# A later place for ScalarE's product, and all first-half taps of the last strips on TensorE

**Trace summary.** The page is one execution under the profiler, slowest core; times in us unless marked ns, Lnnn a source line. Parts: engine busy times, 40 slices in busy tenths (PEclk is TensorE's granted clock), DMA queues, the critical chain, the costliest instruction groups (busy, mean ns, idle before and its releaser), DMA issues.

```text
span 1003.5 us, 18586 instructions; the slowest of 8 cores (999.5 to 1003.5 us)
## 1 busy us (share of the span) xinstructions
PE 910.1 (91%) x6766; PEld 527.8 (53%) x6766; DVE 852.9 (85%) x762; ACT 688.9 (69%) x1018; POOL 723.0 (72%) x379
## 2 busy tenths in 40 slices
PE   0889999999999999999999999999999999999974
PEld 0246555555555555555555555555565555655531
DVE  0564898888889889888988988889999999999998
ACT  3736877777677776777767677776767676766652
POOL 0001678878887877887788787788788878888772
PEclk9999999999999999999999999999999999999996
DMA  9909468777777877566666666456556666575671
GB/s 200 208 2 205 113 142 179 172 156 159 158 152 161 191 164 163 134 154 141 140 152 143 144 147 149 116 131 145 123 133 139 141 137 155 129 167 132 144 167 41
DMA packets 123549, 146.22 MB, mean 146 GB/s; under 512 B 16500, under 2 KB 98628, under 8 KB 123460
## 3 DMA queue, kind: packets, MB, share of 16 engines
q1 hardware_dynamic: 123460, 145.04, 65.2%
HBM read 25.96 MB, written 16.78 MB: 43 GB/s over the span
## 4 chain that ended last, share of the span: by engine, by line
PE 72%; ACT 10%; issue 9%; DVE 6%; SPq 2%; DMA 1%; ACTq 0%; DVEq 0%
PE sums L670 21%; PE fresh L661 20%; PE mixed_h L652 13%; DVE sums L835 5%; PE side L639 4%; ACT plane L482 4%; ACT spectra L467 4%; PE side L633 3%; PE side L623 3%; PE side L619 3%; SPq L300 2%; PE sums L623 1%; PE sums L619 1%; DMA w_band_sb<-in_w_band 1%; ACT spectra L465 1%
## 5 line engine op out<-in xcount | busy, mean ns | idle before, releaser
L835 DVE SCALAR_TENSOR_TENSOR sums<-plane,w_dw_sb,sums 128x1024 f32<-128x1024 f32 (+1 forms) x516 | 638.8, 1273 | 90.9 <-ACT sums L504 82.9
L661 PE MATMUL fresh<-sq,filtered 128*128 128x128 f32 x2048 | 293.0, 286 | 34.3 <-ACT plane L482 34.3
L661 PEld LDWEIGHTS fresh<-sq,filtered 128*128 128x128 f32 x2048 | 247.8, 191 | 131.8 <-issue 125.0
L365 POOL TENSOR_TENSOR filtered<-copied_h,gains 128x1024 f32<-128x1024 f32 x122 | 289.2, 2370 | 4.2 <-PE fresh L661 2.5
L670 PE MATMUL sums<-band,diagonals 96*32 96x512 f32 x2016 | 231.1, 599 | 4.4 <-DVE gate L835 4.4
L382 POOL TENSOR_TENSOR X<-projected,X 128x512 f32<-128x512 f32 x63 | 81.2, 1289 | 158.8 <-ACT projected L526 158.8
L482 ACT COPY plane<-fresh 128x512 f32<-128x512 f32 x256 | 150.5, 588 | 64.0 <-PE fresh L661 59.8
L378 POOL TENSOR_TENSOR gate<-second,gate 128x1024 f32<-128x1024 f32 x63 | 148.5, 2358 | 10.0 <-ACT gate L514 0.8
L372 POOL TENSOR_TENSOR second<-product,second 128x1024 f32<-128x1024 f32 x63 | 150.5, 2389 | 4.9 <-DVE second L835 4.9
L652 PE MATMUL mixed_h<-w_in_sb,spectra 64*128 64x256 f32 x1024 | 145.2, 402 | 1.0 <-DVE filtered L810 1.0
L474 ACT COPY copied_h<-mixed_h 128x1024 f32<-128x1024 f32 x122 | 122.6, 1005 | 32.1 <-PE mixed_h L652 32.1
(11 more groups left out here) (81 smaller groups left out, 682.2 us busy)
## 6 DMA issues: line engine op xcount, KB each, us to landing
band<-plane SPq DMA_DIRECT2D x768, 130.0 KB, 2.5
X<-in_x SPq DMA_DIRECT2D x64, 256.0 KB, 4.9
result<-X SPq DMA_DIRECT2D x126, 128.0 KB, 2.5
stat_x<-in_x SPq DMA_DIRECT2D x32, 256.0 KB, 5.4
filtered<-in_w SPq DMA_DIRECT2D x1, 288.0 KB, 8.4
sq<-in_square SPq DMA_DIRECT2D x1, 256.0 KB, 6.3
result<-X SPq DMA_DIRECT2D x4, 64.0 KB, 2.1
w_in_sb<-in_w_in SPq DMA_DIRECT2D x1, 128.0 KB
```

The lines of the kernel that those rows point to most:

```text
L365: nc.gpsimd.tensor_tensor(filtered[:, u % UNITS, :, :], copied_h[:, u % 2, :, :], gains[:, :].unsqueeze(1).broadcast_to([128, 4, 2 * HID]) ...
L661: last = nc.tensor.matmul(fresh[:, r, :], filtered[:, u % UNITS, 2 * (r % 2) + r // 2, HID * c:HID * c + HID], to_pixels, start=True, stop ...
L835: nc.vector.scalar_tensor_tensor(out=goes, in0=window(n, c, tap, row, rows), scalar=w_dw_sb[:, c, tap:tap + 1], in1=there, op0=ALU.mult, o ...
```

**Starting point.**

| | before |
|---|---|
| time, median of 3 | 1005.18 us |
| profiled execution: time; span of the slowest core | 1005.31 us; 1003.5 us |
| TensorE matmul (PE) busy | 910.1 us, 91% |
| VectorE (DVE) busy | 852.9 us, 85% |
| ScalarE (ACT) busy | 688.9 us, 69% |
| GpSimd (POOL) busy | 723.0 us, 72% |
| chain that ended last | PE 72%, ACT 10%, issue 9%, DVE 6% |

**Reference program.**

```
# layer 0
x = x + conv3x3(sign(groupnorm(x)), sign(w0))            # 64 -> 64 channels
# layer 1
h  = w_in @ groupnorm(x)                                 # 64 -> 256 channels
h  = irfft2(rfft2(h in 8x8 patches) * fft_params)
h  = depthwise_conv3x3(h, w_dw)                          # nine taps a channel
x1, x2 = split(h, 2)                                     # 128 channels each
x  = x + w_out @ (gelu(x1) * x2)                         # 128 -> 64 channels
# x: (32, 64, 128, 128) float32
```

**Patch.** The product of a strip is issued behind the last copy of pixels of the step instead of ahead of the third. For strips 60 to 62 TensorE does three columns of x1's taps instead of two and VectorE none; GELU reads the sums in PSUM, and the taps of strips 61 and 62 wait for the GELU of the strip before, since `sums[0]` is the same bank.

```diff
@@
+TAIL = N - 4
@@ def vector_ops(n):
     if n == LAST:
         return [(1, tap, 4 * q, 4) for tap in range(SEED_TAP + 1, ADDED_TAP) for q in range(2)]
+    if n >= TAIL:
+        return [(1, tap, 0, PS) for tap in range(SEED_TAP + 1, ADDED_TAP)]
@@ def keep_pixels(n, q, c):
-                act.wait_ge(tapped, taps_done(n - RING + q, c))
+                if c == 0 and n - RING + q >= TAIL:
+                    act.wait_ge(started, n - RING + q + 1)
+                else:
+                    act.wait_ge(tapped, taps_done(n - RING + q, c))
@@ def gelu(n):
+                if n >= TAIL:
+                    act.wait_ge(started, n + 1)
+                    act.wait_ge(side_full, USES[n + 3, "P"])
+                    nc.scalar.activation(gate[:, :], flat(sums[0][:, :, :]), ACT.Gelu).then_inc(gelu_done, 1)
+                    return
@@ ScalarE's loop
-                if real(t - 3):
-                    multiply(t - 3)
                 if real(t - 1):
                     keep_pixels(t - 1, 1, 0)
                 if real(t - 4) and t - 4 < LAST:
                     keep_projection(t - 4)
                 if real(t - 1):
                     keep_pixels(t - 1, 1, 1)
+                if real(t - 3):
+                    multiply(t - 3)
                 if real(t) and t and t % RING == 0:
                     pad_top(t)
@@ def start_taps(n):
-                pe.wait_ge(tapped, taps_done(n - 1, 0))
-                pe_taps(n, 0, sums[0][:, 0:4, :], PE_COLUMNS)
-                pe_taps(n, 1, sums[0][:, 4:8, :], PE_COLUMNS).then_inc(started, 1)
+                if n > TAIL:
+                    pe.wait_ge(gelu_done, n)
+                else:
+                    pe.wait_ge(tapped, taps_done(n - 1, 0))
+                columns = 3 if n >= TAIL else PE_COLUMNS
+                pe_taps(n, 0, sums[0][:, 0:4, :], columns)
+                pe_taps(n, 1, sums[0][:, 4:8, :], columns).then_inc(started, 1)
```

**After the run.** The edit saved 1.7% of the run time.

The kernel takes 988.2 us after the change (median of 4 runs, 987.73 to 988.97) against 1005.2 us: ratio 0.9827, 95% interval 0.9812 to 0.9841. The profiled run has a span of 985.9 us on its slowest core (before 1003.5 us).

What follows compares the result with a forecast made beforehand. The prediction took TensorE to set the pace once the pipeline is full, its largest wait inside the loop being for ScalarE's pixel copy. It summed 1005.2 - 22 - 3 + 1.5 = 982 us, range 976 to 992.

Steps and rivals of the forecast that it cites:

- TensorE waits 0.53 us in each full step for the copy: Convolving steps, strips 3 to 44 of the loop: TensorE's wait for ScalarE's late pixel copy goes, 42 x 0.53 = 22 us gained.
- In the steps behind the convolution the late seed makes VectorE the limit: Some 17 steps after convolution: seed about 0.5 us later, VectorE nearly full; only 0.2 us a step gained, 3 us in all.
- Taking nine operations (some 11 us) from VectorE gains nothing: Tail: the one sums buffer makes taps wait for GELU; strips come 13 to 15 us apart, against 37.85 us for three.
- The tail loses 1.5 us: Last strips, TensorE with a third column of taps: 1.5 us lost, a fall of TensorE's clock in the waits as risk.
- The strongest way to a slower kernel: Copy still waits, for the spectrum's eviction; late seed costs 0.2 us in each of 17 steps, tail 3 us: 1011 us.

**Why the prediction was right about the gain and wrong about the tail.**

It forecast 982 us, faster, in a range of 976 to 992 us. Measured are 988.2 us: faster, in the range, by 17 us instead of 23 us. **The main cause of the gain is that ScalarE's product no longer delays the copy that TensorE waits for.** With the product's move alone the kernel took 982.32 us against 1004.93 us, and with the tail's change alone 1005.47 us, the same as before. **What held the gain below the forecast is the tail: there TensorE's granted clock fell to 0.50, and the change of the tail took 5.9 us back.**

- *TensorE waits 0.53 us in each full step for the copy, and this wait goes: 22 us in 42 steps.* Right. TensorE's waits for the copy fell from 34.3 us to 3.8 us, and the stretch from the seed of strip 0 to that of strip 42 from 616.12 to 595.24 us, 20.9 us less. With half of the product left ahead of the copy the distance from the projection to the next block of pixels was 1.18 us, against 1.60 us with all of it and 1.01 us with none. So 0.72 us of product cost 0.17 us and 1.14 us cost 0.59 us: 0.55 us hide behind the projection, and only what reaches past it costs time. The Trainium skill says in "Perfetto Trace Analysis", section "Optimizing Scalar/DVE Operations", that when ScalarE isn't saturated but causes bubbles on another engine, breaking its instructions up may let work be done sooner; the kernel with the product in two halves agrees, 984.55 us.
- *In the steps behind the convolution the late seed makes VectorE the limit, so they give only 3 us.* Right: 2.3 us (237.31 to 235.05 us from strip 42 to 60). There 8.9 us of TensorE's waits for the copy went, and nine new waits for VectorE's last tap came, 5.6 us in all. That the late product causes these is shown by the kernel with only half of it behind the last copy: they were 1.0 us in all, and the stretch took 232.47 us.
- *Taking nine operations (some 11 us) from VectorE gains nothing, since the strips of the tail then are 13 to 15 us apart by a loop of TensorE and ScalarE through GELU.* The mechanism was right: VectorE is busy for only 9.0 to 9.6 us of each stretch, and with unused matmuls put into TensorE's two waits for GELU, which held its clock up, the seeds came 13.66, 14.12 and 10.49 us apart, 38.27 us in all, as long as the 38.17 us of before. The third distance is shorter than forecast. Of this loop 2.1 us are the product's new place: with the old place kept for the last four strips, a core whose granted clock stayed at 1.00 took 36.19 us.
- *The tail loses 1.5 us, with a fall of TensorE's clock as the risk.* This term failed: it lost 5.9 us (988.2 less the 982.32 us of the product's move alone). The fall of the clock was counted as a risk and left out of the sum, and it came on every core. TensorE waits 1.78 and 3.67 us for the GELU of strips 60 and 61; at the end of each wait its granted clock falls to 0.50, the 1.2 GHz level, and the 48 matmuls that follow take 8.71 and 8.51 us on the slowest core (core 5) instead of 5.36 us: 6.5 us for two strips. These matmuls were just moved onto the loop that spaces the strips, so their time is paid: the stretch of strip 61 took 17.47 us, against 14.12 us where the waits were filled. In the kernel before TensorE's last taps ran slow too, but VectorE set the pace there. On the core shown here (core 5) its trace has 6.76 us for the taps of strip 62, 3.64 us at full clock:

```profile
971.91 6.76 PE L670 MATMUL sums<-band,diagonals 96*32 96x512 f32 x32 [3.89 <-DVE gate L835]
```

The prediction had priced three columns from a row at full clock only, 5.36 us.

The clock as cause was shown by an addition: with 3 and 7 matmuls of no use put into these two waits the kernel took 981.76 us, all taps were back at 5.36 us on all eight cores, and no dependency had been taken away. The Trainium skill, in "TensorE: Matmul & The Clock Gate", section "HAM oscillation — how this bites in real kernels", tells of a kernel in which waits for DMA between bursts of matmuls throttle the array, so that each next burst starts cold; the tail, where the waits are for GELU, agrees with 8.71 against 5.36 us.

Product and tail cost only together. With the product in its old place for the last four strips the waits for GELU were 0.74 and 2.64 us, the taps of strip 61 ran at full clock on all cores and those of strip 62 on five of eight, and the kernel took 981.08 us. Behind the last copy the product stands ahead of seed and GELU, and makes these waits a us longer.

The strongest way to a slower kernel, that the copy would still wait for the spectrum's eviction, didn't happen: the copy runs right behind the eviction and is done before the projection.

**What to carry to other kernels.**

When an in-order engine evicts for the pacing engine, look for what it runs just ahead of the eviction: what hides behind the pacing engine's next piece of work is free (0.55 us here), and what reaches past it is paid in every step. Before work is moved from another engine onto TensorE at the end of a kernel, ask whether TensorE will then wait there; price the moved matmuls by rows at both clock levels, as the lower one is paid in full where the matmuls have become the critical loop. A gain that vanishes in the tail can be found by cutting the run at the same instruction of the same strips in both traces.

**What the runs showed of the hardware that I had not expected.**

The same program gave other clocks on other cores of one execution. In the changed kernel, behind the same wait of 1.77 to 1.78 us, the taps of strip 61 took 5.36 us on cores 2 and 6, 7.05 us or 7.06 us on cores 0, 4 and 7, and 8.40 to 8.71 us on cores 1, 3 and 5. That is where most of the spread of the spans comes from, 981.0 us on core 2 and 985.9 us on core 5.

A wait need not be filled to the end for the clock to stay: with 3 and 7 unused matmuls in the two waits for GELU, and idle times of 0.29 and 0.46 us left behind them, the granted clock was 1.00 in all three stretches from strip 60 to 63. Too much filling costs its own time: with 6 and 13 matmuls the taps kept 5.36 us as well, and the kernel took 984.87 us.
